# Graph kernel, scatter stage: indirect writes without a bound, running positions as two bf16 parts

### What is the reference?

```python
x_col = x[dst]
neigh = x_col * sigmoid(x_col @ Wa_w + Wa_b)
aggr = segment_sum(neigh, src, num_segments=12500)
out = tanh(x @ Wn_w + Wn_b + (aggr @ Wg_w + Wg_b))
```

### Which lines change?

The writes lose their bound. Padding edges, which the bound dropped, go to rows behind the table (16 x 128 of them): `skip` holds for each padding edge the difference that leads there, made once ahead of the loop. The running positions are kept relative to the middle of each part and as two bf16 numbers whose sum they are: TensorE adds the old position to the count in PSUM (two more products with the identity), ScalarE copies the sum to the high part (rounded to bf16), and VectorE subtracts it from the sum for the low part. The ranking starts with two bf16 products in place of one f32 product. The part's middle is added back where `place` is made.

```diff
# constants
+ASIDE = SPOTS + PG * ALIGN
+HALF = PAIRS * ALIGN // 2
-FAR = float(2 ** 22)
+BANKED = 16
# stage_buckets, once
+            pool.iota(lane_row_i[:], [[P, BANKED]], base=ASIDE, channel_multiplier=1).then_inc(numbered, 1)
-            link_up(dve.tensor_scalar(k.skip, k.cols[:, 1], float(NODES_P), FAR, ALU.is_ge, ALU.mult))
+            link_up(dve.tensor_copy(lane_row[:], lane_row_i[:]))
+            for n in range(PARTS):
+                link_up(dve.tensor_scalar(lane_rows[:, n], lane_row[:], float(n * PAIRS * ALIGN + HALF), None, ALU.subtract))
+            for n in range(PARTS):
+                part_of = slice(n * SPAN, (n + 1) * SPAN)
+                link_up(dve.scalar_tensor_tensor(k.skip[:, part_of].rearrange("p (c b) -> p c b", b=BANKED),
+                                                 k.cols[:, 1, part_of].rearrange("p (c b) -> p c b", b=BANKED), float(NODES_P),
+                                                 bc(lane_rows[:, n].unsqueeze(1), [P, SPAN // BANKED, BANKED]), ALU.is_ge, ALU.mult))
...
# stage_messages0, VectorE
-                dve.tensor_tensor(place[:, r], spot[:], k.skip[:, items(g)], ALU.add).then_inc(places, 1)
+                dve.scalar_tensor_tensor(place[:, r], spot[:], float(n * PAIRS * ALIGN + HALF), k.skip[:, items(g)],
+                                         ALU.add, ALU.add).then_inc(places, 1)
             def move_on(g, s, n):
-                dve.wait_ge(counted, g + 1)
+                dve.wait_ge(headed, g + 1)
                 wait(dve, ranked, g)
-                dve.tensor_tensor(k.base[:, 1 - s], k.base[:, s], ps_count[:, 0:TILES], ALU.add).then_inc(based, 1)
+                dve.tensor_tensor(low_part[:, 1 - s], ps_count[:, 0:TILES], high_part[:, 1 - s], ALU.subtract).then_inc(based, 1)
...
-            dve.scalar_tensor_tensor(k.z_type[:], k.skip, LOW / FAR, k.z_type[:], ALU.mult, ALU.add).then_inc(masked, 1)
+            dve.wait_ge(places, GS)
+            dve.tensor_scalar(k.skip, k.skip, 1.0, LOW, ALU.min, ALU.mult).then_inc(masked, 1)
+            dve.wait_ge(masked, 1)
+            dve.tensor_tensor(k.z_type[:], k.skip, k.z_type[:], ALU.add).then_inc(masked, 1)
# TensorE
             def count(g, s, n):
                 pe.wait_ge(hots, 2 * g + 1)
-                pe.wait_ge(based, g + n + 1)
+                pe.wait_ge(based, g + 2 * n + 2)
+                pe.matmul(ps_count[:, 0:TILES], k.identb[:], high_part[:, s], start=True, stop=False)
+                pe.matmul(ps_count[:, 0:TILES], k.identb[:], low_part[:, s], start=False, stop=False)
                 for t in range(W):
-                    mm = pe.matmul(ps_count[:, 0:TILES], k.allb[:], hot[:, s, t, 0:TILES], start=(t == 0), stop=(t == W - 1))
+                    mm = pe.matmul(ps_count[:, 0:TILES], k.allb[:], hot[:, s, t, 0:TILES], start=False, stop=(t == W - 1))
...
-                pe.matmul(rank, k.ident[:], bc(k.base[:, s].unsqueeze(1), [P, W, TILES]), start=True, stop=False)
+                pe.matmul(rank, k.identb[:], bc(high_part[:, s].unsqueeze(1), [P, W, TILES]), start=True, stop=False)
+                pe.matmul(rank, k.identb[:], bc(low_part[:, s].unsqueeze(1), [P, W, TILES]), start=False, stop=False)
# ScalarE
+            def head(g, s):
+                act.wait_ge(counted, g + 1)
+                wait(act, ranked, g)
+                act.copy(high_part[:, 1 - s], ps_count[:, 0:TILES]).then_inc(headed, 1)
             def step(i, sums):
                 for r in range(RING):
+                    head(RING * i + r, r % 2)
                     send(i, r)
# GpSimd
                         pool.indirect_dma_start(k.table_d[:], bass.IndirectOffsetOnAxis(place[:, r, t:t + 1], 0),
-                                                rows[:, r, t, :], None, bounds_check=SPOTS - 1, oob_is_err=False
-                                                ).then_inc(landed[r], 16)
+                                                rows[:, r, t, :], None).then_inc(landed[r], 16)
```

More of the change, by code:

```diff
@@ L43 @@
 SPOTS = PARTS * PAIRS * ALIGN
+ASIDE = SPOTS + PG * ALIGN
 FILLS = 7
+HALF = PAIRS * ALIGN // 2
+assert HALF < 2 ** 16
 PB = -(-PAIRS // P)
 WIDE = D + 1
-FAR = float(2 ** 22)
+BANKED = 16
 SRC_HI, SRC_LO, LANES = 13, 8, 8
@@ L505, in stage_buckets @@
         part = c.sb("b_part", [P, 1], I32)
+        lane_row_i = c.sb("b_lane_row_i", [P, BANKED], I32)
+        lane_row = c.sb("b_lane_row", [P, BANKED])
+        lane_rows = c.sb("b_lane_rows", [P, PARTS, BANKED])
         part_hi_i = c.sb("b_part_hi_i", [P, 1], I32)
@@ L561, in _ @@
             link_up(dve.tensor_copy(k.src_low[:], number[:]))
-            link_up(dve.tensor_scalar(k.skip, k.cols[:, 1], float(NODES_P), FAR, ALU.is_ge, ALU.mult))
-            dve.wait_ge(numbered, 2)
+            dve.wait_ge(numbered, 3)
+            link_up(dve.tensor_copy(lane_row[:], lane_row_i[:]))
[6 more added lines that the diff above has]
+                                                 bc(lane_rows[:, n].unsqueeze(1), [P, SPAN // BANKED, BANKED]), ALU.is_ge, ALU.mult))
             link_up(dve.tensor_copy(pair_no[:], pair_no_i[:]))
@@ L587, in _ @@
             link_up(dve.tensor_tensor(need[:], upto[:], need[:], ALU.subtract))
+            link_up(dve.tensor_scalar(k.begin[:], need[:], float(ALIGN), float(HALF), ALU.mult, ALU.subtract))
             for n in range(PARTS):
-                link_up(dve.tensor_scalar(k.begin[:, n], need[:, n], float(ALIGN), float(n * PAIRS * ALIGN), ALU.mult, ALU.add))
-            link_up(dve.tensor_tensor(k.fill_at[:].rearrange("a (r t) -> a r t", r=PARTS), k.begin[0:1], total[0:1, :, 0:TILES], ALU.add))
+                link_up(dve.scalar_tensor_tensor(k.fill_at[:, n * TILES:(n + 1) * TILES], k.begin[0:1, n], float(n * PAIRS * ALIGN + HALF),
+                                                 total[0:1, n, 0:TILES], ALU.add, ALU.add))
             for n in range(PARTS):
@@ L878, in stage_messages0 @@
                                       "summed", "rowed", "counted"))
-        based = c.sem("m_based")
+        high_part = c.sb("m_high_part", [P, 2, TILES], BF16)
+        low_part = c.sb("m_low_part", [P, 2, TILES], BF16)
+        based, headed = c.sem("m_based"), c.sem("m_headed")
         landed = [c.sem(f"m_landed{r}") for r in range(RING)]
@@ L983, in matrices, with results @@
                 dve.tensor_scalar(pick[:, s], high[:, r], k.type_row[:, 0:1], None, ALU.is_equal).then_inc(picks, 1)
-            def results(g, r, i):
+            def results(g, r, i, n):
                 s = r % 2
@@ L995, in results @@
                 wait(dve, landed[r], 16 * W * i)
-                dve.tensor_tensor(place[:, r], spot[:], k.skip[:, items(g)], ALU.add).then_inc(places, 1)
+                dve.scalar_tensor_tensor(place[:, r], spot[:], float(n * PAIRS * ALIGN + HALF), k.skip[:, items(g)],
+                                         ALU.add, ALU.add).then_inc(places, 1)
             def move_on(g, s, n):
-                dve.wait_ge(counted, g + 1)
+                dve.wait_ge(headed, g + 1)
                 wait(dve, ranked, g)
-                dve.tensor_tensor(k.base[:, 1 - s], k.base[:, s], ps_count[:, 0:TILES], ALU.add).then_inc(based, 1)
+                dve.tensor_tensor(low_part[:, 1 - s], ps_count[:, 0:TILES], high_part[:, 1 - s], ALU.subtract).then_inc(based, 1)
             def begin(n):
-                wait(dve, based, RING * PER * n + n)
-                dve.tensor_copy(k.base[:, 0], k.begin[:, n]).then_inc(based, 1)
+                wait(dve, based, RING * PER * n + 2 * n)
+                wait(dve, headed, RING * PER * n)
+                wait(dve, ranked, RING * PER * n - 1)
+                dve.tensor_copy(high_part[:, 0], k.begin[:, n]).then_inc(based, 1)
+                dve.wait_ge(based, RING * PER * n + 2 * n + 1)
+                dve.tensor_tensor(low_part[:, 0], k.begin[:, n], high_part[:, 0], ALU.subtract).then_inc(based, 1)
             def choose(i, r):
@@ L1031, in step @@
                     if not (isinstance(g, int) and g == 0):
-                        results(g - 1, (r - 1) % RING, i if r else i - 1)
+                        results(g - 1, (r - 1) % RING, i if r else i - 1, n if r or not isinstance(i, int) or i % PER else n - 1)
                     move_on(g, r % 2, n)
@@ L1044, in _ @@
                     step(i, n, n >= 1)
-            results(GS - 1, RING - 1, STEPS - 1)
+            results(GS - 1, RING - 1, STEPS - 1, PARTS - 1)
             dve.wait_ge(types, GS)
-            dve.scalar_tensor_tensor(k.z_type[:], k.skip, LOW / FAR, k.z_type[:], ALU.mult, ALU.add).then_inc(masked, 1)
+            dve.wait_ge(places, GS)
+            dve.tensor_scalar(k.skip, k.skip, 1.0, LOW, ALU.min, ALU.mult).then_inc(masked, 1)
+            dve.wait_ge(masked, 1)
+            dve.tensor_tensor(k.z_type[:], k.skip, k.z_type[:], ALU.add).then_inc(masked, 1)
             with dve.Fori(LATE, SUMS) as i:
@@ L1902, in build @@
     k.basis_d = nc.dram_tensor("basis_rows", [NODES_P, D], F32).ap()
```

(3 more changed lines are left out.)

### What does the profiler show before the change?

How to read it: one execution, slowest core, us unless ns; L and a number is a source line. 1 busy time by engine, 2 the same in 40 slices (tenths; PEclk the granted TensorE clock), 3 DMA queues, 4 the chain that set the end, 5 groups by cost and what they waited for, 6 DMA issues and landing times. The chain is left out here.

```text
span 5320.2 us, 115702 instructions
## 1 busy us (share of the span) xinstructions
PE 3713.9 (70%) x23652; PEld 2778.2 (52%) x23757; DVE 3445.2 (65%) x10170; ACT 2635.1 (50%) x6674; POOL 3375.0 (63%) x3384
## 2 busy tenths in 40 slices
PE   1266666878777877887675477777777777777774
PEld 1255544666666666666565344444444444444442
DVE  3665556788878877888666655555555555555555
ACT  0121111344433434344573177777777777777774
POOL 2037777777777777777300177777777777777771
PEclk9587888999999999999997755555555555555555
DMA  3476534886688666666564533333333333333334
GB/s 112 112 165 131 117 88 118 198 206 164 159 199 207 175 159 157 163 163 163 153 181 126 121 80 76 80 77 76 75 78 75 75 79 75 75 75 77 75 74 109
DMA packets 573097, 647.70 MB, mean 122 GB/s; under 512 B 95985, under 2 KB 506674, under 8 KB 572664
## 3 DMA queue, kind: packets, MB, share of 16 engines
q1 hardware_dynamic: 401055, 397.11, 30.6%
q0 software_dynamic: 107328, 215.37, 15.9%
q10 hardware_dynamic: 64409, 32.54, 2.5%
HBM read 459.60 MB, written 197.85 MB: 124 GB/s over the span
## 5 line engine op out<-in xcount | busy, mean ns | idle before, releaser
L1166 POOL DMA_INDIRECT message_rows<-m_rows,m_place x1664 | 1717.6, 1032 | 546.4 <-issue 465.2
L1573 POOL DMA_INDIRECT g_rows<-h_rows,g_place x1664 | 1615.7, 971 | 565.9 <-issue 425.6
L1742 PE MATMUL g_ps<-g_rows,g_member 128*128 128x129 f32 x3328 | 1206.2, 495 | 439.4 <-DVE acc L1674 224.6
L1742 PEld LDWEIGHTS g_ps<-g_rows,g_member 128*128 128x128 f32 x3328 | 832.7, 311 | 736.6 <-issue 366.1
L1127 ACT COPY m_rows<-m_ps_rows 128x512 f32<-128x512 f32 x416 | 243.6, 585 | 1477.0 <-DMA message_rows<-m_rows,m_place 1141.9
L1812 ACT ACTIVATE g_member<-g_away,g_weight,g_minus 128x128 f32<-128x128 f32 x1664 | 820.0, 493 | 61.0 <-PE g_ps L1742 0.4
L1674 DVE SCALAR_TENSOR_TENSOR acc<-acc,g_shrink,g_ps 128x129 f32 x1664 | 577.5, 347 | 387.0 <-DVE acc L1674 200.4
L1095 PE MATMUL m_ps_sum<-m_back,m_match 128*128 128x128 f32 x4992 | 672.9, 285 | 146.1 <-DVE sum_rows L1020 75.9
L1095 PEld LDWEIGHTS m_ps_sum<-m_back,m_match 128*128 128x128 f32 x4992 | 603.1, 195 | 177.3 <-DVE sum_rows L1020 98.3
L1807 ACT ACTIVATE g_away<-iota,dst_cols 128x128 f32<-128x128 f32 x1664 | 644.6, 387 | 0.0
L1079 PE MATMUL m_ps_rows<-node_rows,m_member 128*128 x3328 | 529.5, 307 | 149.6 <-issue 141.0
(11 more groups left out here) (276 smaller groups left out, 4756.2 us busy)
## 6 DMA issues: line engine op xcount, KB each, us to landing
m_back<-message_rows SPq DMA_DIRECT2D x416, 387.0 KB
m_wide<-item_dst SPq DMA_DIRECT2D x416, 128.0 KB
g_wide<-item_dst SPq DMA_DIRECT2D x104, 512.0 KB
message_rows<-zero SPq DMA_DIRECT2D x392, 129.0 KB, 5.1
m_high<-item_high SPq DMA_DIRECT2D x416, 87.0 KB
message_rows<-m_rows,m_place POOLq DMA_INDIRECT x1664
g_rows<-h_rows,g_place POOLq DMA_INDIRECT x1664
pre_rows<-sum_rows ACTq DMA_DIRECT2D x14, 448.0 KB, 6.9
```

What stands on the lines that cost most here:

```text
L1166: pool.indirect_dma_start(k.table_d[:], bass.IndirectOffsetOnAxis(place[:, r, t:t + 1], 0), rows[:, r, t, :], None, bounds_check=SPOTS - 1 ...
L1573: pool.indirect_dma_start(rows[:, r, j, 1:D + 2], None, k.h1_d[:], bass.IndirectOffsetOnAxis(place[:, r, j:j + 1], 0)).then_inc(row_in[r], 16)
L1742: pe.matmul(ps[:, j % BANKS, 0:D + 1], member[:, j % SLOTS], rows[:, r, j, 0:D + 1], start=True, stop=True).then_inc(summed, 1)
```

### How long did it take before?

| what | value |
|---|---|
| median of 3 | 5301.9 us (5299.26 to 5305.39) |
| profiled execution | 5321.95 us, its span 5320.2 us |
| busy over the span | PE 70%, PEld 52%, DVE 65%, ACT 50%, POOL 63% |
| bounded writes, L1166 | 1664, 1717.6 us of POOL |
| unbounded gathers of the attention stage, L1573 | 1664, 1615.7 us of POOL |

### What was predicted before the run?

The prediction took GpSimd's 1,664 indirect writes to pace the scatter stage. From 5301.9 us it took 50 for the bound and added 4 for set-up, giving 5256 us, range 5195 to 5312.

### Faster or slower?

New time over old: 0.9973, so close to no change.

The kernel took 5286.49 us (median of 8 runs, 5281.8 to 5292.3) against 5300.81 us for the kernel before (8 runs) on the same chip: a ratio of 0.9973, with a 95% interval of 0.9963 to 0.9984. That is 14 us faster; 46 had been forecast. The profiled execution took 5284.18 us; that of the kernel before, 5321.95, lies 21 us above its median, so differences of 10 us between those two profiles alone are not read here.

What follows compares the result with a forecast made beforehand.

Steps and rivals of the forecast that it cites:

- GpSimd paces the scatter stage: Scatter stage: GpSimd's writes plus 0.30 us idle before each fill 298.8 and 295.2 of 300 us; other engines have slack.
- The bound is worth 0.03 us per write: Scatter stage's 1,664 indirect writes: without the bound, 0.98 us falls to the attention gather's 0.95, saving 50 us.
- As an upper case, the write's mean could fall by 0.061 us to the gather's: Scatter stage's writes: mean falls from 1032 to the gather's 971 ns, saving about 100 us.
- The set-up costs 4 us: Outside the loop: a few more operations over the edge columns add 4 us.
- Writing the padding rows costs GpSimd nothing: Scatter stage: padding rows are now written too, into spread places, and no wait of GpSimd hangs on that.
- ScalarE's copy of the high part could hold VectorE and cost 125 us: Scatter stage: 0.3 us added to each of 416 groups loses 125 us against 50 gained, about 5380 us; slower 0.15.

### Why was the prediction right in its direction and wrong in its size?

The main cause of the measured 14 us is the check of the bound that GpSimd no longer makes in each of the 1,664 indirect writes: an undisturbed write takes 967 ns in place of 978, 18 us in all, on the engine that paces the scatter stage. Putting back a bound that no row exceeds brought the write back to 0.98 us and cost 0.30 to 0.43% (16 to 23 us) on the whole change; with the positions left in f32, the same bound cost 0.35% (19 us). About 4 us of it were given back in the attention stage, whose code nobody changed.

- **GpSimd paces the scatter stage: right.** Before, its busy time and the 0.30 us ahead of each write filled 295 to 299 of 300 us, and after it 299. From the first write to the last, its own steps, 1,664 x (1.019 + 0.30) = 2195 us, are all but 9 us of the 2204 us that the stage's writes took.
- **The bound is worth 0.03 us per write, because an unbounded gather takes 0.95 us where the bounded write takes 0.98: this step failed.** The row was of another instruction, and its lower time is not the absence of a bound. With a bound put on the gathers and nothing else changed, the gather went from 952 to 1004 ns: there the check costs 52 ns, on a write 11. So the difference between the two rows, 978 - 952 = 26 ns, is 11 ns of check and 15 ns by which an unbounded write (967 ns) is longer than an unbounded gather. The mis-sized term of the sum was 50 us and measured 18.
- **As an upper case, the write's mean could fall by 0.061 us to the gather's: it didn't.** It fell by 0.013 (1032 to 1019 ns). Over half of the distance between the means lies in held writes, not in the undisturbed ones: the mean stood 54 ns above the undisturbed write, and for the gather 19 ns. Some 310 of the writes took over 1.05 us before, and some 300 after; the last section shows two operations of VectorE behind which many of them end.
- **The set-up costs 4 us: wrong, it costs nothing.** Ahead of the scatter stage VectorE's padding work grew from 1.03 to 3.45 us (0.18 + 0.80 + 2.47), but it then waits for TensorE's count of the edges, and that wait shrank from 13.84 to 11.36 us. From its first operation to its last this set-up took 52.5 us before and after.
- **Writing the padding rows costs GpSimd nothing: right.** With the whole change and a bound that no row exceeds, all padding rows are written, and an undisturbed write took 0.98 us, as in the kernel before, which drops them.
- **ScalarE's copy of the high part could hold VectorE and cost 125 us: rightly held less likely.** With the two bf16 parts alone, and the bound kept, the kernel was 0.14% faster than before (0.9986, 0.9977 to 0.9995). VectorE waited 94.6 us for the copies in all, out of its slack, and GpSimd waited no longer for the places than before.
- **What no step of the prediction had: the stage behind.** The attention stage took 2294.0 us before and 2297 to 2299 us in three kernels with the changed programs. It is not the tiles' place in SBUF (the old tile kept: 2298.7 us), nor the tensors' in HBM (a longer table: 2293.2 us and 1.0001). It moved with the instructions ahead of it: five more operations of VectorE and one more of GpSimd, none of which the kernel needs, brought it to 2281.1 us and the kernel to 0.9978 (0.9968 to 0.9987). So a part of any small difference here comes with what stands ahead of the stage in the programs; how it acts stays open, and the last section tells what the traces show of it.

The change alone without the missing check was 0.16% slower than the kernel before, and about half of these 8 us are the attention stage's 4; the other half is inside the uncertainty of the runs and stays unexplained.

### What carries over to other kernels?

A price is read from the instruction that will change: a neighbour that looks alike, here a gather for a write, may differ in its base time and in the price of the same option, and one run with that option put on the neighbour shows it. A part that leaves the engine which sets the pace is worth its own time and no more; multiply the undisturbed row's difference, not that of the means, which carry other engines' interference. Below half a per cent, put a kernel with idle instructions beside the change, since six of them alone moved this one by 0.2%.

### What did the runs show of the hardware?

**The check of a bound** on an indirect DMA of 128 rows of 129 f32 costs GpSimd 7 to 11 ns on a write from SBUF (978 ns with it, 967 and 971 without) and 52 ns on a gather (1004 and 952), also where no row exceeds the bound. With a bound, GpSimd's sequencer runs a MOVE of 29 ns ahead of each DMA; the idle time ahead of it is 0.30 us with and without, so that this adds nothing.

**Writes held behind VectorE.** The timeline of the kernel after, three writes with two comparisons of VectorE, each made once per group: `m_pick` (bf16) and, right behind it, `m_match` (f32, both inputs in SBUF):

```profile
1203.03 0.54 DVE L1033 TENSOR_TENSOR m_match<-m_back,iota 128x384 f32<-128x384 f32 x1
...
1203.32 1.09 POOL L1200 DMA_INDIRECT message_rows<-m_rows,m_place  x1 [0.30 <-issue]
...
1271.69 0.54 DVE L1033 TENSOR_TENSOR m_match<-m_back,iota 128x384 f32<-128x384 f32 x1
...
1271.69 1.38 POOL L1200 DMA_INDIRECT message_rows<-m_rows,m_place  x1 [0.30 <-issue]
...
1275.92 1.23 POOL L1200 DMA_INDIRECT message_rows<-m_rows,m_place  x1 [0.30 <-issue]
...
1276.37 0.34 DVE L1000 TENSOR_SCALAR m_pick<-m_high,type_row 87x512 bf16<-87x512 bf16 x1
```

The first two writes began while `m_match` was running, and both ended 0.84 us after it. From 1200 to 1800 us, of the writes that began with at least 0.1 us of `m_match` still to come (31 before, 35 after), all but one ended 0.84 to 0.86 us after it; in most of them `m_pick` was already over. At the third write `m_pick` ends at 1276.71 us and the write at 1277.15, 0.44 us later. In the same stretch, every write in which `m_pick` ended 0.79 to 0.92 us after the write's start ended 0.44 to 0.46 us after it, before and after the change alike; where it ended 0.32 to 0.37 us after the start, the write was an undisturbed one. In that stretch of the kernel after, `m_pick` overlaps 74% of the writes over 1.05 us and 8% of those up to 1.00 us, and `m_match` 85% and 6%. The Trainium skill, on the page "SBUF — State Buffer", section "Who interferes with whom", says that VectorE's fast two-port modes and GpSimd share a pair of SBUF ports under an exclusive lock, and that whoever comes second waits for the whole instruction. The trace fits this for `m_pick` where the write ended 0.44 to 0.46 us after it, but not in 14 writes of each kernel in which `m_pick` began 0.75 to 0.90 us after the write: these took 1.06 to 1.22 us and ended 0.09 to 0.12 us before `m_pick` did. That it is this lock is the page's reading, and no run here took either comparison away.

**What stands ahead of a loop.** The attention stage's loop, the same in all these kernels but for the one with bounded gathers, took 2281 to 2299 us, with less than 3 us between kernels whose programs on VectorE, ScalarE and TensorE agree in length. VectorE waits for nothing visible 24 times at the head of this loop, about 3 us each (70.3 to 77.1 us in all), as often as the loop turns back. The pages of the profile list a DMA queue named "instruction"; in the attention stage of the kernels before and after it reads (packets, MB, share of the DMA engines):

```profile
q14 instruction: 254, 2.08, 0.3%
...
q14 instruction: 278, 2.28, 0.3%
```

These are 24 more, one for each turn. The three kernels with the whole change, the ones that took 2297 to 2299 us, have 278 packets there, and 42 or 43 waits at `acc` (34.6 us in the kernel after); the other seven have 254 or 255, and 2 to 18 waits. But among those seven the loop took from 2281 to 2294 us, so the count is not the whole of it. The Trainium skill's page "Runtime: NRT & Kernel Launch", section "Instruction fetch mechanics", says that instructions stream in blocks, and that a branch to a target out of the window in hand waits for a fetch. The waits at the turns and the packets of this queue agree with it; that the shifted blocks are what moved the stage is inferred, since no run here moved the code alone.
